# Sixteen softmax reciprocals widened to 256 columns on VectorE instead of ScalarE

**Profiler page.** The page is one execution under the profiler, slowest core; times in us unless marked ns, Lnnn a source line. Parts: engine busy times, 40 slices in busy tenths (PEclk is TensorE's granted clock), DMA queues, the critical chain, the costliest instruction groups (busy, mean ns, idle before and its releaser), DMA issues. The chain is left out here.

```text
span 2439.9 us, 39079 instructions
## 1 busy us (share of the span) xinstructions
PE 1979.0 (81%) x12374; PEld 1454.0 (60%) x12378; DVE 1108.6 (45%) x2471; ACT 897.5 (37%) x1893; POOL 617.8 (25%) x578
## 2 busy tenths in 40 slices
PE   6797969454899999826999945699999998487698
PEld 5474636322233332325999944599999997265597
DVE  6855730643777777224332336422222221476221
ACT  2403632022777777501333321133333332154122
POOL 0103900000000000041444402244443442084243
PEclk9798989776899999966999976799999998798799
DMA  4002210013211111092212218322222221204621
GB/s 146 1 1 92 94 37 1 20 45 96 55 51 34 51 35 33 8 300 70 34 32 35 34 44 271 107 34 35 35 35 34 35 33 26 61 1 158 211 35 25
DMA packets 125315, 151.55 MB, mean 62 GB/s; under 512 B 27468, under 2 KB 105647, under 8 KB 125087
## 3 DMA queue, kind: packets, MB, share of 16 engines
q1 hardware_dynamic: 78351, 103.71, 13.1%
q0 software_dynamic: 24288, 31.81, 8.1%
q10 hardware_dynamic: 22578, 14.76, 2.1%
HBM read 114.63 MB, written 37.36 MB: 62 GB/s over the span
## 5 line engine op out<-in xcount | busy, mean ns | idle before, releaser
L1332 PE MATMUL banks<-m_rowsT,x_normT 128*128 128x128 f32 x4032 | 480.1, 278 | 13.0 <-issue 7.3
L1332 PEld LDWEIGHTS banks<-m_rowsT,x_normT 128*128 128x128 f32 x4032 | 469.6, 195 | 30.1 <-issue 13.5
L1341 PE MATMUL banks<-m_w,m_hT 128*128 x2016 | 463.0, 383 | 7.3 <-ACT m_hT L1599 5.6
L1341 PEld LDWEIGHTS banks<-m_w,m_hT 128*128 128x128 f32 x2016 | 377.1, 192 | 56.4 <-issue 8.4
L1609 ACT ACTIVATE m_y<-banks,m_weight 128x256 f32<-128x256 f32 x126 | 59.6, 473 | 635.0 <-PE banks L1344 528.9
L2013 ACT ACTIVATE sh_pT<-banks 128x1024 f32<-128x1024 f32 x256 | 250.8, 1024 | 26.3 <-PE banks L1972 26.2
L1599 ACT ACTIVATE m_hT<-banks,m_bias 128x128 f32<-128x128 f32 x848 | 229.8, 387 | 79.4 <-PE banks L1332 75.0
L2037 DVE TENSOR_REDUCE sh_mhalf<-banks 128x1 f32<-128x512 f32 x308 | 194.2, 683 | 35.5 <-PE banks L1921 35.5
L1527 DVE TENSOR_SCALAR m_bias<-m_b 128x8 f32 x108 | 21.4, 198 | 395.1 <-ACT m_hT L1599 395.1
L1267 POOL DMA_INDIRECT scratch_acc<-m_y,m_row_ids x106 | 167.4, 1579 | 119.9 <-ACT m_y L1609 76.2
L1524 DVE TENSOR_SCALAR x_normT<-m_w 128x2048 f32 x129 | 158.5, 1229 | 73.6 <-issue 69.2
(11 more groups left out here) (347 smaller groups left out, 2618.2 us busy)
## 6 DMA issues: line engine op xcount, KB each, us to landing
m_w<-L_W SPq DMA_DIRECT2D x32, 1024.0 KB, 16.3
m_w<-L1f_W SPq DMA_DIRECT2D x16, 1024.0 KB, 13.6
a_bt<-bias SPq DMA_DIRECT2D x16, 616.0 KB, 3.9
scratch_parts<-sp_part SPq DMA_DIRECT2D x48, 128.0 KB, 1.9
sh_ks<-scratch_parts SPq DMA_DIRECT2D x96, 64.0 KB, 2.3
scratch_rows<-x_norm ACTq DMA_DIRECT2D x3, 2048.0 KB
sh_qs<-scratch_parts SPq DMA_DIRECT2D x90, 64.0 KB, 2.4
scratch_acc<-x_resid ACTq DMA_DIRECT2D x2, 2048.0 KB, 18.0
```

Of the source, the lines that this page charges most:

```text
L1332: mm = pe.matmul(ps[:, H_BANK[u] + f // 4, f % 4 * P:(f % 4 + 1) * P], w1_tile[:, u, k, f * P:(f + 1) * P], rowsT[:, u, k, :], start=(k == ...
L1341: mm = pe.matmul(ps[:, Y_BANK[u], 0:D], hT[:, u, f, :], w2_sb[:, bass.ds(e, 1), f, :], start=(f == 0), stop=(f == FB - 1 and b2 is None))
```

**Timings so far.**

| | us |
|---|---|
| median of 3 | 2441.89 |
| lowest, highest | 2441.68, 2448.51 |
| the profiled execution | 2441.68 |
| span of its trace | 2439.9 |
| busy: PE, DVE | 1979.0 (81%), 1108.6 (45%) |
| busy: ACT, POOL | 897.5 (37%), 617.8 (25%) |

**Computes.**

```python
q, k, v = (heads(x_norm @ Wq), heads(ctx @ Wk), heads(ctx @ Wv))   # 16 heads of 16
s = q @ k.T / sqrt(16) + bias          # 2nd layer; a mask in the 4th
p = softmax(s)                         # over the 77 keys
out = merge(p @ v) @ Wo
```

**Patch.** The copy that widens the reciprocals is taken out of ScalarE's stream, where it stood behind the exponential of the next tile, and put into VectorE's, right behind the reciprocal. The wait for TensorE to have read the buffer `rs` of two tiles earlier moves with it, and a wait for the reciprocal itself is added ahead of the copy.

```diff
             def reciprocals(t):
                 dve.wait_ge(halved, 3 * t + 3)
                 dve.tensor_reduce(sums[:, t % 2, :], halves[:, t % 2, :, 0:MAIN // 4], AX, ALU.add).then_inc(sums_done, 1)
                 dve.wait_ge(sums_done, t + 1)
                 if t >= 2:
-                    dve.wait_ge(rs_wide, t - 1)
+                    dve.wait_ge(rT_mm, t - 1)
                 dve.reciprocal(rs_one[:, t % 2, :], sums[:, t % 2, :]).then_inc(rs_done, 1)
+                dve.wait_ge(rs_done, t + 1)
+                dve.tensor_copy(rs[:, t % 2], rs_one[:, t % 2, :].unsqueeze(2).broadcast_to([P, HEADS, DK])).then_inc(rs_wide, 1)
...
-            def widen_reciprocals(t):
-                act.wait_ge(rs_done, t + 1)
-                if t >= 2:
-                    act.wait_ge(rT_mm, t - 1)
-                act.copy(rs[:, t % 2], rs_one[:, t % 2, :].unsqueeze(2).broadcast_to([P, HEADS, DK])).then_inc(rs_wide, 1)
-
...
                 if t + 1 < NT:
                     exponential(t + 1)
-                widen_reciprocals(t)
             reciprocals_turned(NT - 1)
```

**Predicted.** The prediction took a loop through VectorE and TensorE to set the pace in the attention tiles. To 2442 us it added 27 x 0.75 = 20 us, minus 0.2 us, giving 2462 us, range 2440 to 2490.

**After the run.** Change in run time: +0.93%.

The kernel after took 2460.18 us (median of six), the kernel before 2441.6 us beside it: a ratio of 1.0093, with a 95% interval of 1.0074 to 1.0111. It is slower by 0.9%.

A forecast was written before the change was run, and what follows sets the result against it.

The forecast's parts named there:

- 20 us of loss: In the two headed attention stages: about 27 tiles, each 0.75 us longer, 27 x 0.75 = 20 us.
- The copy on ScalarE: ScalarE's widening copy, about 0.4 us, lies outside the loop through VectorE and TensorE; removing it gains nothing in the tiles.
- The wait until the subtraction ends: In each tile the new VectorE copy waits until GpSimd's subtraction L678 ends at 267.79, then takes 0.29 us.
- GpSimd's next instruction going first again: After the subtraction, L685 (1.29 us) runs before the copy: about 2.0 us more per tile, time near 2496 us.
- The term of 0.75 us per tile: After L678, 0.29 us of copy and 0.36 us of L781 start L751 near 268.4 instead of 267.66.
- a gain of 0.2 us at the ends: At most two stage ends gain some 0.1 us each from removing ScalarE's copy; 0.2 us was subtracted.
- The prediction's other five tiles: Tiles of the predicted 27 beyond the 22 steady intervals, priced at the same 0.75 us each.

**Why the prediction was right, and where its sum was off.**

The prediction was 2462 us, from 20 us of loss; 2460.2 us was measured. The direction, the mechanism and, nearly, the total were right. Two terms of the sum were not, and they offset each other: the steady tiles were priced 5.1 us too high and the rest of the stages 2.9 us too low. That the total came so close is in part luck.

**The main cause.** VectorE's copy from SBUF to SBUF (the on-chip memory that both engines work on) was not done until the GpSimd instruction that was running had ended. It stood behind GpSimd's 2.25 us subtraction in every steady tile and was recorded with 1.83 us instead of 0.29. VectorE works in order, so the residual addition and the bias addition behind it were late, and the tile grew from 5.31 to 5.83 us. The proof is the form of the instruction: with the same 256 elements widened at the same place by a reduction over an axis of length one, the instruction took 0.42 us beside the subtraction, and the kernel took 2442.99 us beside 2443.75 us for the kernel before. The Trainium skill, page "VectorE: DVE Perf Modes", section "Mode 2×_2P — use both read ports for one tensor", says that a single-source copy between SBUF tiles uses both read ports and gets two elements a cycle even in f32. The rates here agree: 0.29 us for the free copy, 0.42 us for the reduction. That an exclusive lock on a shared port pair is what blocks is the account of the Trainium skill, page "SBUF — State Buffer", section "SBUF: two separate sides". No run here looks at the ports; the runs show which form is blocked, and until when.

**The copy on ScalarE was worth nothing.** The prediction held that ScalarE's copy of 0.40 us lay outside the loop that sets the pace. This step held. With the copy off ScalarE and a reduction in its place on VectorE the time did not move (ratio 1.0006), and with ScalarE's copy kept and a blocked spare copy, which nobody reads, added to VectorE, the kernel was slow all the same (2464.2 us).

**The wait until the subtraction ends.** The prediction had the copy wait until GpSimd's subtraction ends. This step held. In one steady tile the subtraction ended at 274.85 us and the copy at 274.99. With the subtraction in two halves the copy took 0.74 us, the steady tile went back to 5.31 us, and the kernel took 2446.65 us.

**GpSimd's next instruction going first again, the way to 2496 us.** It did not happen. That instruction (L685, the first halving of the exponentials) was ready as the subtraction ended, and the copy did not wait for it. L685 took 1.32 us in the median, against 1.28 before the change and 1.28 with the reduction in the copy's place; the 0.04 us may be what it gave way to the copy's last part.

**The term of 0.75 us per tile was too large; it measured 0.52 us.** The prediction let a whole copy (0.29 us) and a whole residual addition (0.36 us) follow the subtraction. In the trace the copy ends 0.14 us after it, about half its free length. The next two instructions were each recorded 0.07 to 0.08 us before their predecessor's end. Together these take off about 0.3 us; the residual addition was 0.05 us longer.

**The first and the last tiles were priced like steady ones, with a gain of 0.2 us at the ends; they cost more.** Of the 17.8 us in the two stages, 22 steady intervals make 22 x 0.52 = 11.4 us, where the prediction's price gives 22 x 0.75 = 16.5. The prediction's other five tiles, less its gain, make 5 x 0.75 - 0.2 = 3.6 us; 6.4 were measured. The intervals of the first blocked tiles make 3.5 of them (in the second stage 6.39 and 6.54 us where there were 5.09 and 5.37), and the drain from the last bias addition to the end of the stage makes 2.9 (0.65 and 2.21). In the first blocked tile TensorE did wait for the reciprocals, for 1.55 us (timeline of the second stage, after; L757 is the bias addition of that stage):

```profile
2159.67 1.58 DVE L772 COPY a_rs<-a_rs_one 128x256 f32<-128x256 f32 x1
...
2161.30 0.69 PE L887 MATMUL banks<-ident,a_rs 128*128 128x128 f32 x2 [1.55 <-DVE a_rs L772]
...
2167.71 1.50 DVE L757 TENSOR_TENSOR a_s<-banks,a_bt 128x616 f32<-128x616 f32 x2 [0.57 <-PE banks L876]
```

Behind that wait TensorE's granted clock was 0.51 from 2161.3 to 2164.0, and L757 again had to wait for the scores, for 0.57 us. The first stage shows the same: a wait of 1.60 us, then a clock of 0.50 from 239.7 to 242.0. With the spare copy, where the reciprocals came from ScalarE, TensorE waited at most 0.37 us for them and had a clock of 1.00 behind its turning of the same tile, and the interval took 5.83 and 5.89 us instead of 6.47 and 6.54. So the late reciprocals and the lower clock behind them cost 1.3 us in the two stages.

In the drain of the second stage TensorE waited 1.56 us, and then its granted clock was lower for a while (the stretches of the kernel after; the clock is the third number from the end):

```profile
2233.00:2238.00 5.00, 4.04 (x36) 2.62 (x34) 4.93 (x7) 3.06 (x6) 3.97 (x4) 1.00 0.01 3
2238.50:2243.00 4.50, 4.24 (x24) 2.97 (x24) 1.75 (x6) 3.06 (x6) 2.27 (x4) 0.65 0.00 0
```

At a mean of 0.65, which mixes the levels of 1.2 and 2.4 GHz, the four projection matmuls took 1.91 us, against 1.03 us at the same place before. The first stage had the same wait of 1.56 us and no such fall, and neither had the second stage with the spare copy, whose drain took 17.17 us instead of 18.70; so what decides it is not settled here. The lower clock makes about 1.5 of the 2.21 us.

**What to carry to other kernels.**

Ahead of moving a small operation to VectorE, look at what GpSimd runs at that moment. A double-rate copy between SBUF tiles (here 256 f32 elements in 0.29 us) is then priced by the rest of GpSimd's instruction (here 0.29 us became 1.83). An idle gap on VectorE absorbs that only as far as it reaches: here 1.30 us were too short for the copy of 1.83 us, and enough for the 0.74 us that it took behind half a subtraction. Where GpSimd is busy most of the time, a form without the double rate (here a reduction, 0.42 us) can be the faster one; and since VectorE works in order, everything queued behind the blocked instruction pays too. In the profile the sign is a duration far above its group's least one, on an instruction that ends as one of GpSimd's does.

**What the runs showed of the hardware.**

- The blocked time is recorded as busy time of VectorE: it counted 34.48 busy us of 34.90 in the steady part of the first stage, and the wait appears in no bracket and in no list of waits.
- When the GpSimd instruction ended, the waiting copy did not have to wait for the GpSimd instruction behind it, neither at the end of the whole subtraction (it ended 0.14 us later) nor between its two halves (0.74 us instead of 1.83).
- A copy that has been waiting ended 0.14 to 0.16 us after the GpSimd instruction that held it, against 0.29 us from a free start.
- The other VectorE instructions of the tile that ran beside GpSimd's subtraction (the sum 0.41 us, the reciprocal 0.25, and the residual addition in the kernel before 0.36) were not stretched.
- In both stages of the kernel after, and in both drains of the kernel with the halved subtraction, TensorE's granted clock fell to between 0.50 and 0.69 behind a wait of 1.41 to 1.60 us; three other waits of 1.56 us had no fall behind them.
